# The experts of the gated tiles packed six to a word, and the gate of a tile in one Silu

### What does this kernel compute?

```python
x = x + attention(layernorm(x))                 # 16 heads of 16, rotary, causal
x = x + long_convolution(layernorm(x), ctx)     # 128 channels in groups of 8, with a gate
x = x + experts(layernorm(x))
```

```python
router_logits = x @ gate_w.T
routing_probs = softmax(router_logits)
topk_w, topk_idx = jax.lax.top_k(routing_probs, 4)      # weights then made to sum to 1
h = silu(x @ w_gate.T) * (x @ w_up.T)                   # 176 inner values, for each picked expert
sparse += (h @ w_down.T) * weight
```

### Which lines change?

It has two parts.

**The table.** PE's row of experts is now 84 numbers, in 14 words of 6. DVE multiplies each by 16 to the power of its place in the word (a constant row, loaded behind iota), adds up sixes and copies the sums to `table` as int32. PE loads words 0 and 1 ahead of tile 0, and word s/6 + 2 in each step s that 6 divides. The expert of a tile is shifted and masked out of its word's register. The order shows that the two register operations stand at the tile's first use, ahead of the first group of gate_up.

**The gate.** One Silu of all 128 rows x 256 columns takes the place of two on the parts that are wanted, so DVE no longer zeroes the gate's buffers. inner_tile makes its 64 last values twice from the inputs, instead of making one half (together with the first 112 values, by a zero in the gate's unused part) and waiting to write the other; its three products do not wait for each other. The gate's rows keep their places, so one operand of a product comes from rows 64-127 where the other comes from rows 0-63.

```diff
+PACK = 6
+WORDS = -(-TILES // PACK)
+TAB = PACK * WORDS
...
-            experts = {}
+            experts, words = {}, {}
+
+            def load_words(first, n):
+                for w in range(first, min(first + n, WORDS)):
+                    words[w] = pe.value_load(table[0:1, w:w + 1])
+
+            def expert(t):
+                return pe.snap((words[t // PACK] >> (4 * (t % PACK))) & (EXPERTS - 1))
+
+            load_words(0, 2)
...
                     if piece is gate_up and s < TILES:
-                        experts[s] = pe.value_load(table[0:1, s:s + 1], min_val=0, max_val=EXPERTS - 1)
+                        experts[s] = expert(s)
+                        if s % PACK == 0:
+                            load_words(s // PACK + 2, 1)
...
                 if t == 0:
-                    act.wait_ge(s_set, 14)
-                to, g = bsg[t % 2], psum[2 + t % 2]
-                nc.scalar.activation(to[0:IN_B, 0:P], g[IN_B:P, P:2 * P], ACT.Silu, scale=1.0 / WS)
-                nc.scalar.activation(to[0:IN_A, P:2 * P], g[0:IN_A, 0:P], ACT.Silu, scale=1.0 / WS).then_inc(t_sg.sem, 1)
+                    act.wait_ge(s_w_lo, UNITS)
+                nc.scalar.activation(bsg[t % 2], psum[2 + t % 2][:, 0:E], ACT.Silu, scale=1.0 / WS).then_inc(t_sg.sem, 1)
...
                 dve.wait_ge(s_tab_pe, 3)
-                nc.vector.tensor_copy(table[:], bank("cv3")[0:1, 128:128 + TAB]).then_inc(s_table, 1)
+                nc.vector.tensor_tensor(digits, bank("cv3")[0:1, 128:128 + TAB], iota_sb[0:1, TAB:2 * TAB], ALU.mult)\
+                    .then_inc(s_tab, 1)
+                dve.wait_ge(s_tab, 8)
+                nc.vector.tensor_reduce(packed, digits.rearrange("p (w n) -> p w n", n=PACK), X, ALU.add).then_inc(s_tab, 1)
+                dve.wait_ge(s_tab, 9)
+                nc.vector.tensor_copy(table[:], packed).then_inc(s_table, 1)
...
-            for n in range(2):
-                nc.vector.memset(bsg[n][:, 0:P], 0.0).then_inc(s_set, 1)
-            dve.wait_ge(s_set, 14)
...
-                nc.vector.scalar_tensor_tensor(out=to[0:IN_A, 0:2 * P], in0=g[0:IN_A, P:3 * P], scalar=1.0 / WS,
-                                               in1=sg[0:IN_A, :], op0=ALU.mult, op1=ALU.mult).then_inc(t_in.sem, 1)
-                t_in.wait(dve, t)
-                nc.vector.scalar_tensor_tensor(out=to[IN_B:P, 0:P], in0=g[0:IN_B, P:2 * P], scalar=1.0 / WS,
-                                               in1=sg[0:IN_B, 0:P], op0=ALU.mult, op1=ALU.mult).then_inc(t_inner.sem, 1)
+                for half in (slice(0, IN_B), slice(IN_B, P)):
+                    nc.vector.scalar_tensor_tensor(out=to[half, 0:P], in0=g[0:IN_B, P:2 * P], scalar=1.0 / WS,
+                                                   in1=sg[IN_B:P, P:2 * P], op0=ALU.mult, op1=ALU.mult)
+                nc.vector.scalar_tensor_tensor(out=to[0:IN_A, P:2 * P], in0=g[0:IN_A, 2 * P:3 * P], scalar=1.0 / WS,
+                                               in1=sg[0:IN_A, 0:P], op0=ALU.mult, op1=ALU.mult).then_inc(t_inner.sem, 1)
```

More of the change, by code:

```diff
@@ L36 @@
 SLOTS = TILES * P
-TAB = 80
+PACK = 6
+WORDS = -(-TILES // PACK)
+TAB = PACK * WORDS
 NX = 8
@@ L160, in build @@
         ecol_sb = sb("expert_of_pair", [P, 2], F16)
-        iota_sb = sb("iota", [P, TAB])
+        iota_sb = sb("iota", [P, 2 * TAB])
         minus_half = sb("minus_half", [P, 1])
@@ L234, in build @@
         onehot = [sb(f"tile_onehot{n}", [P, TAB], F16) for n in range(2)]
-        table = sb("table", [1, TAB], I32)
+        table = sb("table", [1, WORDS], I32)
         t_hi = toep_w[0][:].rearrange("p g c n -> p (g c n)").bitcast(F32)
@@ L254, in build @@
         sink = sb("table_sink", [P, 1])
+        digits, packed = st[0:1, 1536:1536 + TAB], st[0:1, 1536 + TAB:1536 + TAB + WORDS]
         psum = [stack.enter_context(nc.psum_tensor(f"ps{n}", [P, 512], F32)) for n in range(8)]
@@ L316, in build @@
         t_xT, t_xhi, t_xlo = signal("tile_x_transposed"), signal("tile_x_hi"), signal("tile_x_lo")
-        t_gu, t_sg, t_in, t_inner = (signal(f"tile_{n}") for n in ("gate_up", "gate", "inner", "inner_twice"))
+        t_gu, t_sg, t_inner = (signal(f"tile_{n}") for n in ("gate_up", "gate", "inner"))
         t_hhi, t_hlo = signal("tile_inner_hi"), signal("tile_inner_lo")
@@ L1324, in mark_tiles @@
                 for n in range(2):
-                    nc.vector.tensor_scalar(onehot[n][:], iota_sb[:], pos[:, n:n + 1], new_f[:, n:n + 1], ALU.is_equal,
+                    nc.vector.tensor_scalar(onehot[n][:], iota_sb[:, 0:TAB], pos[:, n:n + 1], new_f[:, n:n + 1], ALU.is_equal,
                                             ALU.mult).then_inc(s_tab, 1)
@@ L1606, in constants @@
         "ecol": np.stack([expert, expert], axis=1).astype(np.float16),
-        "iota": np.arange(TAB, dtype=np.float32),
+        "iota": np.concatenate([np.arange(TAB), float(EXPERTS) ** (np.arange(TAB) % PACK)]).astype(np.float32),
     }
```

### Where does the old version spend its time?

One profiled execution on the slowest core, in us unless ns is written; L12 is line 12 of the kernel. 1 busy time (PEld: TensorE's weight loads), 2 busy tenths in 40 slices (PEclk: granted clock), 3 DMA queues, 4 the chain that ended last, 5 costly groups with the idle time before them and its releaser, 6 DMA issues.

```text
span 711.5 us, 20909 instructions
## 1 busy us (share of the span) xinstructions
PE 601.4 (85%) x6673; PEld 484.8 (68%) x6673; DVE 493.0 (69%) x1437; ACT 436.0 (61%) x1141; POOL 397.1 (56%) x439
## 2 busy tenths in 40 slices
PE   7888999999999999999999987677676766767672
PEld 2566888898888888887988765555555555555551
DVE  4577789898978989988767775444555555555553
ACT  4777778778777877786677432544444454444551
POOL 2166688888888887888878774000233333333333
PEclk9999999999999999999999999999999999999997
DMA  7724432353233315222011114222445544544533
GB/s 234 246 88 129 135 98 84 105 156 113 67 121 112 115 60 171 69 84 82 17 61 47 38 47 149 70 81 76 117 137 141 150 133 142 145 142 135 147 95 109
DMA packets 55691, 79.09 MB, mean 111 GB/s; under 512 B 7330, under 2 KB 46370, under 8 KB 55588
## 3 DMA queue, kind: packets, MB, share of 16 engines
q1 hardware_dynamic: 37300, 48.51, 22.7%
q0 software_dynamic: 6912, 18.88, 8.5%
q10 hardware_dynamic: 11376, 10.36, 4.2%
HBM read 44.43 MB, written 33.29 MB: 109 GB/s over the span
## 4 chain that ended last, share of the span: by engine, by line
PE 58%; issue 13%; ACT 10%; DVE 7%; POOL 6%; ACTq 4%; DMA 1%; DVEq 0%; POOLq 0%
PE ps L661 8%; PE ps L556 6%; PE ps L792 5%; PE ps L589 5%; PE ps L487 5%; DVE toeplitz_hi L1416 4%; PE ps L683 4%; ACT toeplitz_hi L996 4%; ACTq L1020 4%; PE ps L544 4%; PE ps L609 3%; PE ps L593 3%; PE ps L796 2%; ACT stage L1018 2%; POOL kv_lo L1489 2%
## 5 line engine op out<-in xcount | busy, mean ns | idle before, releaser
L1560 POOL DMA_INDIRECT toeplitz_lo<-y_slots,slots x44 | 42.8, 973 | 150.8 <-DMA y_slots<-kv 101.2
L1397 DVE TENSOR_TENSOR toeplitz_hi<-ps,toeplitz_hi 128x256 f16<-128x256 f32 x79 | 33.5, 424 | 105.1 <-ACT toeplitz_hi L996 105.1
L792 PE MATMUL ps<-w_down_hi,toeplitz_hi 112*128 x158 | 40.2, 277 | 76.5 <-DVE toeplitz_hi L1416 76.5
L779 PE MATMUL ps<-toeplitz_hi,w_gate_up_hi 128*112 128x128 f16 (+1 forms) x948 | 98.8, 221 | 0.3 <-DVE toeplitz_hi L1397 0.3
L1489 POOL TENSOR_TENSOR kv_lo<-kv,kv_hi 128x512 f16<-128x512 f32 x64 | 80.4, 1256 | 30.5 <-ACT kv_hi L908 30.2
L779 PEld LDWEIGHTS ps<-toeplitz_hi,w_gate_up_hi 128*112 (+1 forms) x948 | 88.5, 119 | 1.0 <-issue 0.5
L779 PE MATMUL ps<-toeplitz_hi,w_gate_up_lo 128*112 128x128 f16 (+1 forms) x474 | 88.8, 223 | 0.0
L1528 POOL DMA_INDIRECT x_slots<-x_norm,slots x64 | 69.1, 1079 | 18.9 <-issue 14.6
L1477 POOL TENSOR_TENSOR kv<-ctx_t_sb,v_t 128x512 f32<-128x512 f32 x64 | 69.1, 1089 | 15.9 <-ACT v_t L897 15.7
L792 PEld LDWEIGHTS ps<-w_down_hi,toeplitz_hi 112*128 112x128 f16 x158 | 15.2, 96 | 87.3 <-issue 87.0
L877 ACT ACTIVATE probs<-ps,row_neg_max 128x128 f32<-128x128 f32 x256 | 71.6, 392 | 0.5 <-DVE row_neg_max L1090 0.3
(11 more groups left out here) (226 smaller groups left out, 2103.0 us busy)
## 6 DMA issues: line engine op xcount, KB each, us to landing
stage<-in_w_units SPq DMA_DIRECT2D x36, 512.0 KB, 3.7
x_slots<-zeros SPq DMA_DIRECT2D x15, 512.0 KB, 4.8
toeplitz_hi<-x_slots SPq DMA_DIRECT2D x40, 128.0 KB, 2.3
y_slots<-stage ACTq DMA_DIRECT2D x40, 128.0 KB, 2.5
y_slots<-kv ACTq DMA_DIRECT2D x39, 128.0 KB, 2.5
kv_hi<-x_slots SPq DMA_DIRECT2D x20, 128.0 KB, 2.3
x_slots<-zeros SPq DMA_DIRECT2D x1, 2432.0 KB, 12.4
kv_lo<-x_slots SPq DMA_DIRECT2D x19, 128.0 KB, 2.2
```

What stands on the lines that cost most here:

```text
L779: last = nc.tensor.matmul(to[0:n, col:col + P], egu[b][:, bass.ds(e, 1), kc, at:at + n].rearrange("p a n -> p (a n)"), bxT[a][t % 2][:, kc ...
L792: nc.tensor.matmul(to, bhT[a][t % 2][0:IN_A, 1, :], eda[b][0:IN_A, bass.ds(e, 1), :].rearrange("p a n -> p (a n)"), start=first, stop=False)
```

### How fast was the old version?

| | us |
|---|---|
| runs | 714.65, 720.66, 712.25 |
| median | 714.65 |
| the profiled execution | 713.26 |
| its span in the profile | 711.5 |
| PE busy, whole span | 601.4 (85%) |
| DVE, ACT, POOL busy | 493.0, 436.0, 397.1 |

### What happened to the run time?

New time over old: 0.918, so faster.

The median after is 657.08 us (six runs, 654.72 to 661.73), beside 716.90 for six runs of before (712.25 to 720.66): a ratio of 0.918, 95% interval 0.913 to 0.923. The forecast was 654, 641 to 668.

A forecast was written before the change was run, and what follows sets the result against it. The prediction took PE's own sequencer, with each tile's expert load, to bound the tile loop. Savings of 58.8 + 1.0 + 0.2 = 60.0 us from 713.26 gave 653.3, forecast as a 654 us median, range 641 to 668.

The forecast's parts named there:

- Regular steps: The 75 steps of the tile loop: 186.4 us instead of 245.2, 58.8 us less.
- Shift and mask: Register operations ahead of a tile's first gate_up product: 0.11 us each, 0.20 us a tile, on the path.
- The load part: Each tile's load and the rows behind it on PE's sequencer: 1.10 us of a 3.27 us step.
- First steps: Steps ahead of the regular ones: three short loads go, two register operations come, early loads cost some; 1.0 us less.
- End: The last tile's chain, where the shorter gate work reaches the span once: 0.2 us less.
- Silu and products: Gate work on ScalarE and DVE in a step: off the path, fitting in 2.37 us by 0.4 and 0.2 us.
- DMA and GpSimd: Gathers, stores and combine in the tile loop: nothing is late, DMA share rising from 0.43 to 0.56.
- Rival (a): Tile loop: unneeded loads and added register operations hide, a step is 2.17 us, 82 us less, 632; chance 10%.
- rival (b): Tile loop: another bound near 2.6 us a step, from DVE or slower products; 41.6 us less, 671; chance 10%.
- Rival (c): Tile loop: L1416 really holds the down product, loads run in its shadow; 16 us more, 729; chance 2%.

The follow-up runs named there:

- the masks: The changed kernel with four more register masks for each tile on PE's sequencer: 692.66 us, ratio 0.967 to before.
- the removed wait: The changed kernel without the already met wait on tile_x_lo in turn_x: 652.28 us, ratio 0.910 to before.
- six registers: The changed kernel with an unpacked table, one load filling six registers, no shift and one mask a tile: 671.5 us, ratio 0.939 to before.
- the last kernel: The changed kernel without the waits on tile_x_lo in turn_x and tile_y in down_tile, its load behind the transpositions: 641.28 us, ratio 0.894 to before.

### Why was the prediction right?

The reading of the bound held. The step of 3.27 us that the forecast starts from is the earlier trace rows: 245.20 us for 75 steps, at a granted clock of 1.00, with no engine busy for more than PE's 170.64. The load on PE's sequencer was the limit, not DVE (the run with more DVE work in before), and afterwards the sequencer's rows were the limit still (the masks, the removed wait). By the steps:

- **Regular steps: 186.4 forecast, 187.42 measured**, a difference of 1.0 us in 58, but made of two misses that partly cancel. The eleven loads were put at 0.78 us each and lengthen their steps by 3.07 - 2.40 = 0.67: 11 x 0.11 = 1.2 us too dear. A step without one was put at 2.37 and has a mean of 2.40: 75 x 0.03 = 2.3 us too cheap. The sequencer has small idle spaces that change from step to step (0.25 instead of 0.12 us between the two down products at 550.74 and 550.99, about 0.11 us a step in the mean). A step put together from a few rows contains them only in part: the 2.17 us without shift and mask were really 2.40 - 0.18 = 2.22.
- **Shift and mask: 0.11 us forecast for a row, 0.096 to 0.100 measured** by two routes, and wholly on the path.
- **The load part of 1.10 us.** Right as a sum to 0.05 us (3.27 - 2.22), since all three rows fall. Its composition by runs: without the two rows behind it and with a mask more, a step was 0.26 us shorter. With the mask at 0.10 and a load shorter by 0.12, the two rows were about 0.25 us.
- **First steps 1.0 us less: 1.5 measured.** From the first transposition to the first down product it is 7.51 us after and 9.00 before (9.01 and 8.99 in the two other kernels with the old table, 7.47 with the packed table alone). That is the 1.5 us of the three loads. The 0.5 us that were taken off again for the loads ahead did not arise: these three, of 0.61, 0.31 and 0.30 us, ran between 445.22 and 447.7, beside the filling products and ahead of the first transposition at 447.84, and the packing was done at 445.18.
- **End 0.2 us less: 0.2 more measured.** From the 76th down product to the span's end it is 17.2 us after and 16.9 before. The step from the 76th to the 77th alone is 0.14 us longer (2.19 for 2.05); the last tile's mask comes into it there, and no load goes. The sum had left that out.
- **First stage: nothing forecast, 7.5 us longer in the profiled execution.** The spans differ by 711.5 - 659.9 = 51.6 us, made of 57.8 less in the regular steps, 1.5 less in the first ones, 7.5 more ahead of them and 0.2 more at the end. It goes with the granted clock at the start and ahead of the tiles, as the windows show; between 441 and 444 us products of 256 columns start 0.21 us apart in after, at a granted clock of 0.52, for 0.11 in before. Over all thirteen kernels the order is the same: the first transposition stands at 440.3 us with a mean clock of 1.00 until then, between 442.1 and 444.8 with 0.99, and between 445.2 and 447.8 with 0.98. It is not shown to be the change's own, and the runs speak against it: over these kernels the first down product stood between 449.4 and 455.4 us, at 454.3 with the table part, 454.8 with the gate part (whose time equals that of before), 449.7 with six registers and 451.8 in the last kernel. After's own runs have spans from 652.9 us at a mean clock of 0.991 to 659.9 at 0.979. Why the clock is granted less in one execution than in another, no run here tells.
- **The total.** 60.0 us less were forecast, and the medians differ by 716.90 - 657.08 = 59.8. What the traces give to the change is 57.8 + 1.5 - 0.2 = 59.1, so the sum is right to 1 us, by misses of 1.0, 0.5 and 0.4 us that partly cancel. That the medians agree to 0.2 is luck, as the first stage moves by more. The forecast's 654 (its own sum gives 654.7) lies 3 us under the median mainly because the median of before was 714.65 in the three runs it started from and 716.90 in the six.
- **Silu and products: nothing.** Right (the gate alone), but the reason given, 0.2 us of room on DVE, was too tight: another operation of 0.42 us fits.
- **DMA and GpSimd: hidden.** The share rose to 0.58 (0.56 forecast), and no transfer is among the waits of PE.
- **Rival (a)**, that additions hide, is refuted; **rival (b)**, a bound near 2.6 us, too: after's steps without a load take 2.40, and the last kernel runs a step in 2.27. **Rival (c)** is refuted by the run of before with more DVE work.

### What carries over to other kernels?

Where an engine has many small instructions with addresses made at run time, count the rows on its sequencer as if they were work: here each took more than its own busy time, a register operation 0.10 us for 0.032, a wait that was already met 0.112 for 0.051, a load from memory in after 0.67 for 0.55, and the view of waits can blame an innocent engine for it. Ask of a named releaser which tile's result is really waited for, and look for a place in the trace (an end of a loop) where the suspect is absent. Then take rows away: pack what is loaded, load it where it is short, and leave out every wait that another one implies.

### What did the runs show of the hardware that was not expected?

- A load from memory into a register of PE mostly took 0.30 us behind the transpositions, and behind gate_up 0.32 to 0.81 in nearly all steps, yet 0.298 there too with masks ahead of it. The cause is open.
- A load of six registers took 0.92 to 1.80 us, and behind four of the longer ones the granted clock fell to between 0.52 and 0.86 of full speed for one or two steps.
- A semaphore wait that was met long ago cost 0.112 us of PE's time.
- PE was busy for 184.52 of 185.17 us by the profile in a kernel that two sequencer rows fewer a step made 14.8 us faster.
- The first stage, the same in all these kernels but for a few instructions, ended up to 7.5 us apart in the profiled executions, and the mean granted clock until then differed with it, from 1.00 to 0.98.
